# Sharing the router's lane comparisons between two engines, extra matmuls in two stages, and another order of loads in the first attention

### What does this kernel compute?

```python
def attn(x, Wq, Wk, Wv, Wo, Kq, Kk):            # 16 heads of 64, EPS = 1e-12
    q, k, v = heads(x @ Wq), heads(x @ Wk), heads(x @ Wv)
    def feature_map(t, K):
        f = einsum('hdf,bhld->bhlf', K, t)
        return maximum(concatenate([softmax(f), softmax(-f)], axis=-1), EPS)
    qf, kf = feature_map(q, Kq), feature_map(k, Kk)
    kv = cumsum(kf[:, :, :, None, :] * v[..., None], axis=2)
    o = einsum('bhlf,bhldf->bhld', qf, kv)
    z = einsum('bhlf,bhlf->bhl', qf, cumsum(kf, axis=2)) + EPS
    return merge(o / z[..., None]) @ Wo

def ffn(x, ...):                                 # E = 8 experts, 2 for each token
    gates = softmax(x @ gate_w)
    topw, topi = top_k(gates, 2)
    topw = topw / sum(topw)
    h = gelu(layernorm_of_expert(einsum('td,edh->teh', x, w1) + b1))
    y = einsum('teh,ehd->ted', h, w2) + b2
    out = sum of the two chosen y, by topw
    return layernorm(out + x)

x = x + attn(layernorm(x), ...)
x = x + cross_attention(layernorm(x), context, ...)
x = x + ffn(layernorm(x), ...)
```

### What was edited?

In the first attention, the load of Wk is split in two halves of 512 columns; the key kernels are loaded behind the first half, then come the second half and the rows of batch 0. The zero fill of the key kernels' blocks moves from GpSimd to VectorE. TensorE does 16 transposes of the identity before its first weight transpose. The statistics of x are made for the first tile alone and then for tiles 1 to 3, with a power of their own each; the statistics of batch 3 and the variances of tiles 4 to 15 move behind the first two shifts. In the router, GpSimd makes 6 lane comparisons and VectorE the other 26, and TensorE does 3 matmuls of the identity with an expert's weights behind the table's matmuls; nothing reads what the 16 transposes and the 3 matmuls give. The semaphore counts are adapted throughout.

```diff
...
@@ -201,6 +201,7 @@
             return (*steps[place // every], before + place // every)
 
         ROUNDS = 8
+        WARM = 16
         DVE_BATCH = 72
         HALVES = (slice(0, H // 2), slice(H // 2, H))
 
@@ -221,17 +222,19 @@
                     sp.dma_start(xr[:, TB * b:TB * b + TB, :], x[b].rearrange("(c p) d -> p c d", p=P)
                                  ).then_inc(s_x[b], 16)
 
-                weights(0, Wk)
-                rows_of(0)
-                sp.wait_ge(s_k, 3)
+                wk = Wk.rearrange("(k p) n -> p k n", p=P)
+                sp.dma_start(w_raw[:, 0, :, 0:512], wk[:, :, 0:512]).then_inc(s_w[0], 16)
+                sp.wait_ge(s_dve, 1)
                 kernels(0, Kk)
-                for b in range(1, B):
+                sp.dma_start(w_raw[:, 0, :, 512:1024], wk[:, :, 512:1024]).then_inc(wk_rest_wo, 16)
+                for b in range(B):
                     rows_of(b)
                 weights(1, Wq)
-                sp.wait_ge(s_k, 4)
+                sp.wait_ge(s_k, 3)
                 kernels(1, Kq)
                 sp.dma_start(wv[:, :, :], Wv.rearrange("(k p) n -> p k n", p=P)).then_inc(s_wv, 16)
-                sp.dma_start(wo[:, :, :], Wo.rearrange("(k p) n -> p k n", p=P)).then_inc(s_wo, 16)
+                sp.wait_ge(wk_rest_wo, 16)
+                sp.dma_start(wo[:, :, :], Wo.rearrange("(k p) n -> p k n", p=P)).then_inc(wk_rest_wo, 16)
                 sp.dma_start(m_row.rearrange("p b m -> p (b m)"),
                              on.rearrange("b m -> (b m)").unsqueeze(0).broadcast_to([P, B * M])).then_inc(s_on, 16)
 
@@ -273,15 +276,14 @@
             @block.gpsimd
             def _(pool):
                 make_identity(pool, ident[:, :], s_k)
-                for m in range(2):
-                    pool.memset(k_diag[:, m], 0.0).then_inc(s_k, 1)
+                pool.memset(k_diag[:, 1], 0.0).then_inc(s_k, 1)
                 pool.memset(half[:, :], -0.5).then_inc(s_k, 1)
                 pool.memset(causal[:, :], 1.0).then_inc(s_k, 1)
-                pool.wait_ge(s_k, 6)
+                pool.wait_ge(s_k, 5)
                 pool.affine_select(out=causal[:, :], in_=causal[:, :], compare_op=ALU.is_ge, fill=0.0,
                                    base=0, pattern=[[1, P]], channel_multiplier=-1).then_inc(s_k, 1)
                 pool.memset(v1[:, :, :, HD:VW], 0.0).then_inc(s_k, 1)
-                pool.wait_ge(s_k, 8)
+                pool.wait_ge(s_k, 7)
                 pool.memset(v1[:, :, :, HD:HD + 1], 1.0).then_inc(s_k, 1)
 
                 def power(n, a, z):
@@ -289,7 +291,8 @@
                     nc.gpsimd.tensor_tensor(rstd[:, a:z], rstd[:, a:z], half[:, 0:1].broadcast_to([P, z - a]), ALU.pow
                                             ).then_inc(s_std, 1)
 
-                power(0, 0, TB)
+                power(0, 0, 1)
+                power(1, 1, TB)
 
                 def scale(m, t, par, hs=slice(0, H), part=1):
                     wait(pool, summed[m], t + part + 1)
@@ -298,20 +301,20 @@
                     nc.gpsimd.tensor_tensor(e, e, d.unsqueeze(2).broadcast_to([P, d.shape[1], HD]),
                                             ALU.mult).then_inc(scaled[m], 1)
 
-                power(1, TB, T)
+                power(2, TB, T)
                 for m in range(2):
                     for half_of, hs in enumerate(HALVES):
                         scale(m, 0, 0, hs, half_of)
                 scale(0, 1, 1)
 
                 pool.memset(last_row[:, :], 0.0).then_inc(s_k, 1)
-                pool.wait_ge(s_k, 10)
+                pool.wait_ge(s_k, 9)
                 pool.affine_select(out=last_row[:, :], in_=last_row[:, :], compare_op=ALU.not_equal, fill=1.0,
                                    base=-(KR - 1), pattern=[[0, 1]], channel_multiplier=1).then_inc(s_k, 1)
                 pool.memset(q_aug[:, :], 0.0).then_inc(s_k, 1)
                 pool.memset(zero[:, :], 0.0).then_inc(s_k, 1)
                 pool.memset(max_parts[:, :, :, :], 0.0).then_inc(s_k, 1)
-                pool.wait_ge(s_k, 13)
+                pool.wait_ge(s_k, 12)
                 pool.wait_ge(s_c, 48)
                 for s in range(2):
                     nc.gpsimd.tensor_copy(ck[:, s, :].rearrange("p (d h) -> p d h", h=XH),
@@ -374,6 +377,8 @@
                 def w_transposes(r):
                     m, j = r // 4, 2 * (r % 4)
                     pe.wait_ge(s_w[m], 16)
+                    if r == 2:
+                        pe.wait_ge(wk_rest_wo, 16)
                     if r >= 2:
                         wait(pe, w_ev, r - 1)
                     for i in range(4):
@@ -574,6 +579,8 @@
                     pe.wait_ge(shifted[0], 1)
                     project(wv, half, 0, v_proj, FIRST_V[half])
 
+                for n in range(WARM):
+                    pe.transpose(pT[1][:, 0:P], ident[:, :], ident[:, :])
                 w_transposes(0)
                 w_transposes(1)
                 w_products(0)
...
@@ -817,9 +824,11 @@
             @block.vector
             def _(dve):
                 own = Chain(dve, s_dve)
-                def statistics(b):
+                own.did(nc.vector.memset(k_diag[:, 0], 0.0))
+
+                def statistics(b, tiles=range(TB)):
                     dve.wait_ge(s_x[b], 16)
-                    for t in range(TB * b, TB * b + TB):
+                    for t in range(TB * b + tiles[0], TB * b + tiles[-1] + 1):
                         own.did(nc.vector.bn_stats(stats[:, t, :], xr[:, t, :]))
 
                 def variances(a, z):
@@ -829,22 +838,23 @@
                     own.wait()
                     nc.vector.tensor_scalar(rstd[:, a:z], mv[:, a:z, 1], LN_EPS, None, ALU.add).then_inc(s_var, 1)
 
-                statistics(0)
-                variances(0, TB)
+                statistics(0, range(1))
+                variances(0, 1)
+                statistics(0, range(1, TB))
+                variances(1, TB)
                 dve.wait_ge(s_std, 1)
 
                 def normalise(t):
                     wait(dve, x_tr, t)
-                    if t >= TB:
-                        wait(dve, s_std, 2)
+                    if t:
+                        wait(dve, s_std, 2 if t < TB else 3)
                     nc.vector.tensor_scalar(xn[:, :], xr[:, bass.ds(t, 1), :].rearrange("p a d -> p (a d)"),
                                             mv[:, bass.ds(t, 1), 0], rstd[:, bass.ds(t, 1)],
                                             ALU.subtract, ALU.mult).then_inc(xn_ready, 1)
 
                 normalise(0)
-                for b in range(1, B):
-                    statistics(b)
-                variances(TB, T)
+                statistics(1)
+                statistics(2)
 
                 def shift(m, t, half, par, own):
 
...
@@ -987,6 +997,8 @@
 
                 shift(0, 0, 0, 0, own)
                 shift(0, 0, 1, 0, own)
+                statistics(3)
+                variances(TB, T)
                 denominators(0, 0, 0, own, HALVES[0], 0)
                 normalise(1)
                 denominators(0, 0, 0, own, HALVES[1], 1)
...
@@ -1985,7 +1997,9 @@
         spread_ready, a_done, a_stats, a_used, a_std, o_ready, o_out = sem("spread"), sem("a"), sem("a_st"), sem("a_used"), sem("a_std"), sem("o"), sem("o_out")
 
         OWN_TILE = 2
+        BUSY = 3
         BY_ACT = T // 2 - 2
+        LANES_BY_POOL = 6
         ROUNDS = SLOTS // 4
         y_loads = [(s, 0) for s in y_in] + [(s_gate, 16), (s_w2, 16 * KH), (s_par, 48), (s_ln, 32)]
         GROUPS = [(t, t + 1) for t in range(0, T - 2, 2)] + [(T - 2,), (T - 1,)]
@@ -2088,7 +2102,7 @@
                                         lnb[:, :].unsqueeze(1).broadcast_to([P, TB, D]), ALU.add).then_inc(from_pool, 1)
 
                 pool.wait_ge(g_steps, 3)
-                for t in range(T):
+                for t in range(LANES_BY_POOL):
                     nc.gpsimd.tensor_scalar(at_lane[:, t, :], lanes[:, :], lo[:, 0, t:t + 1], None, ALU.is_equal
                                             ).then_inc(from_pool, 1)
 
@@ -2174,12 +2188,18 @@
                 pe.wait_ge(g_steps, 5)
                 for t in range(T):
                     pe.wait_ge(act_steps, t + 3)
-                    pe.wait_ge(from_pool, t + 2)
+                    if t < LANES_BY_POOL:
+                        pe.wait_ge(from_pool, t + 2)
+                    else:
+                        pe.wait_ge(hot_ready, 2 * t - LANES_BY_POOL + 1)
                     pe.matmul(pT[0][:, 0:2 * SLOTS], at_lane[:, t, :], numbers[:, t, :], start=(t == 0), stop=False)
-                    pe.wait_ge(hot_ready, t + 1)
+                    pe.wait_ge(hot_ready, t + 1 if t < LANES_BY_POOL else 2 * t - LANES_BY_POOL + 2)
                     ins = pe.matmul(pT[0][:, 0:2 * SLOTS], at_lane[:, T + t, :], numbers[:, T + t, :],
                                     start=False, stop=(t == T - 1))
                 ins.then_inc(pairs_done, 1)
+
+                for n in range(BUSY):
```

(18 more changed lines are left out.)

### Where does the old version spend its time?

How to read it: one execution, slowest core, us unless ns; L and a number is a source line. 1 busy time by engine, 2 the same in 40 slices (tenths; PEclk the granted TensorE clock), 3 DMA queues, 4 the chain that set the end, 5 groups by cost and what they waited for, 6 DMA issues and landing times. The chain is left out here.

```text
span 1225.5 us, 29594 instructions
## 1 busy us (share of the span) xinstructions
PE 1140.7 (93%) x11646; PEld 682.4 (56%) x11647; DVE 950.6 (78%) x1733; ACT 612.4 (50%) x1166; POOL 376.5 (31%) x361
## 2 busy tenths in 40 slices
PE   7899899999999999889999999999999847999996
PEld 5576666676677777643443344334443333666665
DVE  5889968987888788788788778877889364767757
ACT  4333333343333433237777767777788621444443
POOL 3322255223422222113201220221000444666651
PEclk9899999999999999999999999999999977999999
DMA  7100025000400000025810670173140170221215
GB/s 248 40 1 2 2 56 106 1 2 1 81 1 2 1 2 2 1 59 83 160 24 9 122 139 2 34 131 79 42 172 2 52 199 27 64 64 60 68 56 207
DMA packets 61928, 73.64 MB, mean 60 GB/s; under 512 B 14336, under 2 KB 53376, under 8 KB 61168
## 3 DMA queue, kind: packets, MB, share of 16 engines
q1 hardware_dynamic: 58016, 61.56, 21.0%
q0 software_dynamic: 3792, 10.36, 2.7%
HBM read 52.86 MB, written 18.78 MB: 58 GB/s over the span
## 5 line engine op out<-in xcount | busy, mean ns | idle before, releaser
L1725 DVE TENSOR_REDUCE neg_max<-pS 128x1 f32<-128x1024 f32 x238 | 284.9, 1220 | 51.2 <-PE pS L1508 51.0
L1640 ACT ACTIVATE pt<-pR 128x512 f32<-128x512 f32 x512 | 286.5, 600 | 73.6 <-PE pR L1531 68.5
L1531 PE MATMUL pR<-qs,ks 100*32 100x512 bf16 x2048 | 190.2, 382 | 1.9 <-ACT pt L1640 1.6
L1508 PE MATMUL pS<-ks,qs 100*32 100x512 bf16 x1904 | 145.2, 380 | 3.3 <-DVE neg_max L1725 1.8
L1545 PE MATMUL b_pO<-pt,b_v 128*32 128x512 f32 x1024 | 134.6, 600 | 2.2 <-ACT pt L1640 1.6
L406 PE MATMUL pP<-w_feat,a_xT 128*128 128x512 f32 x244 | 117.2, 604 | 0.7 <-ACT w_feat L682 0.7
L298 POOL TENSOR_TENSOR kf<-kf,fsum 128x2048 f32<-128x2048 f32 (+1 forms) x17 | 58.1, 3420 | 169.5 <-DVE fsum L873 169.5
L1531 PEld LDWEIGHTS pR<-qs,ks 100*32 100x32 bf16 x2048 | 56.1, 96 | 94.6 <-issue 24.4
L298 POOL TENSOR_TENSOR qs<-qs,fsum 128x2048 f32<-128x2048 f32 (+1 forms) x17 | 58.5, 3446 | 144.9 <-DVE fsum L873 144.9
L709 ACT COPY qfT<-pT 128x512 f32<-128x512 f32 x64 | 37.2, 582 | 128.3 <-PE pT L434 128.3
L1387 POOL COPY qs<-max_rows 3x512 bf16<-3x512 bf16 x60 | 36.5, 609 | 209.4 <-ACT max_rows L1633 206.3
(11 more groups left out here) (348 smaller groups left out, 2140.3 us busy)
## 6 DMA issues: line engine op xcount, KB each, us to landing
ks<-k_scr SPq DMA_DIRECT2D x8, 768.0 KB
qs<-q_scr SPq DMA_DIRECT2D x24, 256.0 KB
k_scr<-f SPq DMA_DIRECT2D x18, 256.0 KB, 2.8
ks<-k_scr SPq DMA_DIRECT2D x8, 512.0 KB
ks<-in_L_ffn_w_dram SPq DMA_DIRECT2D x2, 2048.0 KB, 10.6
ks<-in_L_ffn_w_dram SPq DMA_DIRECT2D x4, 1024.0 KB, 8.4
ks<-y_rows SPq DMA_DIRECT2D x16, 256.0 KB, 5.2
cx<-in_ctx_dram SPq DMA_DIRECT2D x3, 768.0 KB, 11.5
```

Of the source, the lines that this page charges most:

```text
L1508: ins = pe.matmul(pS1[q:q + XV, slot, 512 * half:512 * half + 512], qs[0:KR, bass.ds(par, 1), h, P * t + q:P * t + q + XV].rearrange("r a ...
L1531: ins = pe.matmul(ring[bank][q:q + XV, :], ks[0:KR, bass.ds(par, 1), h, P * j + q:P * j + q + XV].rearrange("r a n -> r (a n)"), qs[0:KR, ...
L1640: nc.scalar.activation(pt[:, j % 2, i, :], ring[bank], ACT.Exp).then_inc(exp_done, 1)
L1725: nc.vector.tensor_reduce(neg_max[:, hg % 2, u // G, u % G:u % G + 1], pS1[:, u % 2, :], AX_X, ALU.max, negate=True).then_inc(max_done, 1)
```

### How fast was the old version?

| what | value |
|---|---|
| median of 3 runs | 1227.64 us (1222.44 to 1227.86) |
| the profiled execution's own time | 1227.34 us |
| span of the profiled execution | 1225.5 us |
| PE busy | 1140.7 us, 93% |
| DVE busy | 950.6 us, 78% |
| ACT busy | 612.4 us, 50% |
| POOL busy | 376.5 us, 31% |
| granted TensorE clock, mean | 0.979 |
| HBM read, written | 52.86 MB, 18.78 MB |

### Did it help?

New time over old: 0.9956, so close to no change.

The changed kernel takes 1220.1 us (median of 17 runs, 1217.78 to 1225.02) where the kernel before takes 1226.69 us in the same sets of runs (17 runs, 1222.44 to 1229.28). The ratio is 0.9956, 95% interval 0.9946 to 0.9966: 5.4 us faster, between 4.2 and 6.6. The two medians taken alone differ by 6.6 us, the upper end of that interval. The profiled execution has a span of 1218.4 us against 1225.5.

What follows compares the result with a forecast made beforehand. The prediction took the change to act in two places short of work for TensorE, with the router's chain of waits running through POOL. Sum: 3.9 + 2.2 + 1.0 = 7.1 us, 1227.6 to 1220.5 us, range 1217.0 to 1224.5.

Steps and rivals of the forecast that it cites:

- Lanes: Router: with 6 comparisons on POOL and 26 on VectorE, the table is complete some 3.9 us earlier.
- The allowance of half a microsecond to one for TensorE's pairs: Router: after VectorE's comparisons end, TensorE still drains its pairs of matmuls, put at half a microsecond to one.
- The feared way to the other side: Router: VectorE takes 0.36 us a comparison beside POOL, lanes gain nothing, clock stays down; 1230 us, slower: 0.03.
- Clock: Behind the router's pairs: three added matmuls delay nothing; the first up-projection, with its transposes, shortens by 2.2 us.
- First attention: Start of kernel: TensorE transposes the normalised tile almost 2 us sooner, most is given back; 1.0 us gain counted.
- the predicted price: First attention: moved statistics, about 2.4 us with the variances, stand behind VectorE's first shifts, which had 1.01 us of slack.

### Why was the prediction right on the time and wrong on one of its three terms?

The main cause of the faster kernel is the router stretch. With the router's part of the change alone the kernel took 1218.74 us (ratio 0.9937, 0.9923 to 0.9950); with the first attention's part alone 1228.04 us (1.0007, 0.9998 to 1.0017). The time forecast was 1220.5 us and 1220.1 was measured. That closeness is partly luck: the forecast started from a median of 1227.6 us, of three runs, where 17 runs gave 1226.69. The saving forecast was 7.1 us, and the ratio of the whole change gives 5.4 (4.2 to 6.6): too much, because one term had the wrong sign, while another was half a microsecond too small. "Faster by over 0.5%" was called likeliest, at 0.58; the ratio of 0.9956 is a gain of 0.44%, so by it the outcome with the chance of 0.39 came.

- **Lanes: right in size within half a microsecond, but another wait ended last.** The comparisons of lane numbers were divided 6 to 26 between GpSimd (POOL) and VectorE. The prediction had VectorE's 26 comparisons end the stretch and the table ready 3.9 us earlier. They took 4.56 us where 4.7 was reckoned, and the table came 4.39 us earlier, counted from the lane numbers. The allowance of half a microsecond to one for TensorE's pairs was needed, at its lower end: VectorE's comparisons ended at 1010.20 us, and the last pair at 1010.78. TensorE takes the pairs in order and had stood behind POOL's sixth comparison until 1008.94; from there its last 22 matmuls ran without a wait, at 0.07 to 0.08 us each. So POOL's six and TensorE's backlog ended the stretch, and not VectorE's 26. Only this one division was run. The feared way to the other side, VectorE at 0.36 us a comparison beside POOL, did not occur: 26 in 4.56 us is 0.18 each. The kernel before spoke against it already, as VectorE's 16 comparisons took 0.18 us each there with POOL at work all the time. It is POOL that is the slower while both work, 0.70 us for most of its six; in the kernel before it took 0.60 once VectorE's comparisons were done.
- **Clock: right in mechanism, a little too large.** The prediction had the three matmuls lift the clock without delaying anything, for 2.2 us in the first projection and its transposes, and end about when the second gathered tile lands. They took 4.12 us, ended at 1014.7 us, 0.24 us before TensorE could start on the first gathered rows and 1.8 us before the second tile landed, and the first up-projection fell from 3.79 to 1.99 us. With the three matmuls left out it was back at 3.79 us and the kernel at a ratio of 0.9972 (0.9960 to 0.9984) against 0.9956 (0.9946 to 0.9966). The stage from the table to the first result of the projection shrank by 1.55 us between the two traces, and by 1.63 us with and without the matmuls; the projection and the transposes just ahead of it shortened by 2.05 us (1.80 and 0.25), but the second tile's landing, which ends the wait in either case, took 3.16 us against 2.82, and the step behind its transposes 0.16 us more. The Trainium skill, "TensorE: Matmul & The Clock Gate", section "What's actually happening", says that the throttled state is the default and that activity releases it. By that section, the trace agrees: the granted clock is 0.50 through 1000 to 1012 us, while TensorE has short matmuls and idle time between them, 0.85 in the window with the added matmuls and 1.00 from 1016 us on.
- **First attention: wrong, +1.0 us where -1.0 was reckoned.** The step that failed is that the rows come about a microsecond later and the normalised tile no later, so that TensorE transposes it almost 2 us sooner, with half of that left at the end. The rows came 2.6 us later (10.18 against 7.54 us). Their load is now issued at 4.15 us and not at 1.30: the queue waits until 2.02 us for VectorE's zero fill, the two issues of the key kernels take 1.41 us, and that of Wk's second half 0.62. The shorter statistics saved about 0.9 us on the way to the normalised tile, which VectorE began at 12.46 us and not at 10.71. They could have saved more: POOL's power for the first tile was done at 11.65, but VectorE had the statistics of tiles 1 to 3 ahead of the normalising. The transposes of x came 0.2 us earlier than before and not 2, and TensorE had idled for 2.85 us where it had had work. Its clock fell: 0.50 in the window from 14 to 15 us, products 1.91 us and not 1.06, first shift 18.09 us and not 16.62, first residual 79.77 and not 78.75. The two other kernels with this first attention unaltered had that residual at 80.16 and 80.29 us, the one other with the old first attention at 78.53. What the 16 transposes at the start bring by themselves was not run. In the changed kernel's trace a part of the loss came back later, for a reason that is not known: TensorE starts on the first tile's scores 1.49 us late (46.29 against 44.80 us), and half a microsecond of that is gone at the first residual, behind a later stretch at half clock that all traces have. In the two others the lateness there, 1.40 and 1.53 us, is still whole at the first residual.
- **What of that loss is the clock.** With 16 more transposes in the gap and the rows nearly as late (9.82 us), the clock stayed full, the first shift came at 16.08 us and the first residual at 78.26 us, 0.5 ahead of the kernel before. That is 1.5 us ahead of the changed kernel, more than the loss; of this, rows that came 0.4 us earlier can explain 0.4. Counted from the first transposes of x to the queries' second shift, which leaves the rows out, it took 17.66 us with the gap filled, 17.62 in the kernel before and 19.30 in the changed kernel: the fallen clock costs 1.6 us there, and that accounts for all of the loss. With the rows of batch 0 loaded ahead of the key kernels the first residual came at 77.09 us and the kernel took 1218.38 us (0.9943, 0.9927 to 0.9959); the clock fell in that trace too, in a wait for the key kernels, and at the queries' second shift it was level with the kernel before (30.68 against 30.72 us). Its lead at the first residual came behind that, where the clock returned earlier.
- **Moved statistics: the predicted price is not confirmed.** The prediction charged them against 1.01 us of slack on VectorE. That slack did go: the first shift of the queries waited for nothing and began at 29.76 us, not 27.17. But with the statistics put back and the clock full by chance, the first residual was at 78.60 us, no better than the 78.26 with them moved and the clock kept full by filling. In the changed kernel, with the clock fallen, it took 14.13 us from the first shift to the queries' second, against 14.10 before: the statistics used up the slack there and cost nothing beyond it.
- **Luck in the profiled pair.** Of the 7.1 us between the two spans, 1.37 us arose between the first and the last residual, where the kernel before ran at the lower clock around 502 us. Both traces with the old first attention have that dip, and of the six with the new one only the one with the gap filled; whether the change has a part in it is not shown. The ratio of many runs, 5.4 us, is the number to keep.

### What carries over to other kernels?

When a chain runs through one engine's list of small operations, divide the list so that both engines end at about the same time, and look at the engine that takes their results in order. At 1.02 us a comparison on POOL, over its six, against 0.18 on VectorE, which started 2.8 us later, a division of 6 to 26 ended 1.3 us apart and brought 4.4 us over 16 to 16; no other division was run. Filling a wait of TensorE paid here, where a large matmul follows at once and the filler ends before the awaited data land: three spare matmuls gave 1.6 to 2.0 us. A warm-up at the start can be lost again if the loads are reordered so that a wait opens behind it (2.6 to 2.9 us here, and the clock fell in three of four traces), so look at the clock behind the last wait, not at the one behind the warm-up.

### What did the runs show of the hardware?

- Nearly the same wait ahead of the first transposes of x let the clock fall in some executions and not in others, and at different moments. With the first attention's part alone (a wait of 2.65 us) the granted clock was still 1.00 from 13 to 14 us and 0.50 from 15 to 16; in the changed kernel (2.85 us) it was 0.50 from 14 to 15; without the router's three matmuls (2.62 us) it was 0.50 from 13 on; with the statistics put back (2.92 us) it stayed at 1.00 throughout. The Trainium skill, "TensorE: Matmul & The Clock Gate", section "What's actually happening", says that the monitor's window runs free and does not start with the kernel, so that the moment of a change varies from run to run. By that rule the trace agrees, as far as four executions of slightly different kernels can bear it out.
- In all eight traces the granted clock falls in the first attention between 40 and 45 us, where TensorE waits ahead of the first tile's scores (the last of these waits is 2.6 to 3.5 us long). The moment of its return differs: from 48 to 52 us the granted clock is 0.66 in the kernel before, 0.67 in the changed one and 1.00 with the rows of batch 0 first. From the start of the first group of the scores' matmuls to that of the second it takes 6.47, 5.68 and 4.99 us in these three.
- The row of the granted clock is not to be trusted at the start of the span. In the kernel before it reads 1.00 from 10 to 13 us, but eight products took 1.92 us from 11.40 and 1.06 us from 13.80. The changed kernel's eight products took 1.91 us from 14.13, where its granted clock reads 0.50. A duration of the same instruction elsewhere is the better witness.
- The first of POOL's comparisons took 1.79 us and the second 1.56, both begun while VectorE still worked on the matrices `numbers`; the others took 0.70 us beside VectorE's comparisons and 0.60 us behind them. What slows the first two was not tried. VectorE's pace was 0.18 us in both kernels.
